# Two residual-and-norm passes folded into neighbouring attention and expert phases, and attention operands loaded by batch

### What is the reference?

```python
# x: (16, 256, 256), ctx: (16, 256, 256); 16 batches of 256 tokens, 16 heads
x = _layernorm(x + _L0_attn_ref(x, w_qkv, b_qkv, w_proj, b_proj))     # self attention, head size 16
x = _layernorm(x + _L0_xattn_ref(x, ctx, ctx, Wq, bq, Wk, bk, Wv, bv, Wu, bu))  # cross attention, head size 64
x = _layernorm(x + _L0_ffn_ref(x, router_w, expert_w1, expert_w2))    # top 2 of 8 experts
x = _layernorm(x + _L1_attn_ref(x, ...))                              # rwkv
x = _layernorm(x + _L1_xattn_ref(x, ctx, ctx))                        # window attention, no projection
x = _layernorm(x + _L1_ffn_ref(x, gate_w, gate_b, expert_w, expert_b)) # 8 dense experts, gated
```

### Which lines change?

- `post0` is gone. `phase_cross` loads the self attention's output and x for a batch, projects (4 matmuls, `project_head`), adds the residual, normalises, transposes (4 transposes, `turn_head`) and keeps the transposed batch on the chip. For batches after the first this is spread over the eight head pairs of the batch before.
- `post4` is gone. `phase_experts` transposes the window attention's output (8 transposes, `turn_rows`), adds x4, normalises and transposes back (8, `turn_columns`), one block ahead. Its expert weights are counted on a semaphore of their own.
- `phase_core` loads by batch, in four slots, three batches ahead, its constants first; the self attention's values are now stored unpadded and spread on GpSimd, as in `window`. The parts in DRAM are laid out by batch, so `phase_qkv` and `phase_rwkv` store each block in two halves (512-byte runs, where `phase_qkv` had 1 KB).
- In `phase_rwkv` the second indirect gather of a block is issued later. Several hardware loops of the engines are unrolled.

```diff
-
-    s = g % 2
+NLOAD = 6
+SLOTS = 4
+
+
+def load_batch(eng, q6, k6, qk_parts, n, loaded, pieces=range(NLOAD)):
+
+    s = n % SLOTS
     for piece in pieces:
-        first, count = ((0, 3), (0, 3), (3, 2), (3, 2), (5, 1), (5, 1), (0, 0))[piece]
+        first, count = ((0, 3), (3, 2), (5, 1))[piece // 2]
         rows = slice(first * DH, (first + count) * DH)
-        if piece == NLOAD - 1:
-            eng.dma_start(v[:, s], v_pad[g * 2 * S:(g + 1) * 2 * S, :].rearrange("(k p) c -> p k c", p=P))\
-                .then_inc(loaded[s], 16)
-        elif piece % 2 == 0:
+        if piece % 2 == 0:
             eng.dma_start(q6[rows, s].bitcast(F32),
-                          qk_parts[g, 0, Q_PARTS[first]].unsqueeze(1).broadcast_to([DH, count, H, S]))\
+                          qk_parts[n, 0, Q_PARTS[first]].unsqueeze(1).broadcast_to([DH, count, H, S // 2]))\
                 .then_inc(loaded[s], 16)
         else:
-            eng.dma_start(k6[rows, s].bitcast(F32), qk_parts[g, 1, 0:count].rearrange("a d h n -> d a h n"))\
+            eng.dma_start(k6[rows, s].bitcast(F32), qk_parts[n, 1, 0:count].rearrange("a d h n -> d a h n"))\
                 .then_inc(loaded[s], 16)
...
-                    sp.dma_start(qk_parts[pair, m // 2, :, m % 2 * 8:m % 2 * 8 + 8]
-                                 .rearrange("g a d h n -> (g d h) a n"), parts[:, s, m].bitcast(F32))\
-                        .then_inc(stored[s], 16)
+                    for half in range(2):
+                        sp.dma_start(qk_parts[2 * g + half, m // 2, :, m % 2 * 8:m % 2 * 8 + 8]
+                                     .rearrange("a d h n -> (d h) a n"),
+                                     parts[:, s, m, :, half * S:(half + 1) * S].bitcast(F32))\
+                            .then_inc(stored[s], 16)
                 wait_apart(sp, v_out, i * 4 + (s * 2 + 4), consts, 64)
-                sp.dma_start(v_pad[tok, :].rearrange("(t p) c -> p t c", p=P),
-                             vp[:, s].rearrange("p t h c -> p t (h c)")).then_inc(stored[s], 16)
-
-            paired(sp, NBLK, body)
+                sp.dma_start(v_rows[tok, :].rearrange("(t p) c -> p t c", p=P), vp[:, s]).then_inc(stored[s], 16)
+
+            for n in range(NBLK):
+                body(n // 2, n % 2, n == NBLK - 1)
...
+            def load_rows(n):
+                if n >= 2:
+                    sp.wait_ge(v_spread, n - 1)
+                sp.dma_start(vx[:, n % 2], v_rows[n * S:(n + 1) * S, :].rearrange("(k p) c -> p k c", p=P))\
+                    .then_inc(v_loaded[n % 2], 16)
             sp.dma_start(consts_f32[:, 4], ident_in).then_inc(consts, 16)
             if n_masks:
                 sp.dma_start(consts_f32[:, 0:4], window_masks.rearrange("a p n -> p a n")).then_inc(consts, 16)
+            load_batch(sp, q6, k6, qk_parts, 0, loaded)
+            load_rows(0)
+            load_batch(sp, q6, k6, qk_parts, 1, loaded)
+            load_rows(1)
+            load_batch(sp, q6, k6, qk_parts, 2, loaded)
 
             for n in range(B):
                 for j in range(QUADS):
-                    if n % 2 == 0 and n + 2 < B:
-                        sp.wait_ge(batch_done, n + 1)
-                        load_group(sp, q6, k6, v, qk_parts, v_pad, n // 2 + 1, loaded,
-                                   range(2 * j, min(2 * j + 2, NLOAD)))
-                        if j == 1 and v_rows is not None:
-                            load_rows(n // 2 + 1)
+                    if n + 3 < B:
+                        if j == 0:
+                            sp.wait_ge(batch_done, n + 1)
+                        if j < 3:
+                            load_batch(sp, q6, k6, qk_parts, n + 3, loaded, range(2 * j, 2 * j + 2))
+                    if j == 3 and n + 2 < B:
+                        load_rows(n + 2)
                     sp.wait_ge(o_ready, n * QUADS + j + 3)
                     for c in range(4):
                         h = 4 * j + c
...
-            def spread(g):
-                pool.wait_ge(v_set, 1)
-                pool.wait_ge(v_loaded, 16 * (g + 1))
-                if g >= 2:
-                    pool.wait_ge(batch_done, 2 * g - 1)
-                nc.gpsimd.tensor_copy(v[:, g % 2].rearrange("p t (h c) -> p t h c", c=32)[:, :, :, 0:DH],
-                                      vx[:].rearrange("p t (h c) -> p t h c", c=DH)).then_inc(v_spread, 1)
...
+                sp.dma_start(c[:, s], ctxT[:, tok].rearrange("(k p) n -> p k n", p=P)).then_inc(loaded[s], 16)
+
+            def load_head(n):
+                tok = slice(n * S, (n + 1) * S)
+                if n >= 2:
+                    sp.wait_ge(summed, n - 1)
+                sp.dma_start(a_T[:, n % 2], self_T[:, tok].rearrange("(k p) n -> p k n", p=P))\
+                    .then_inc(a_loaded[n % 2], 16)
+                sp.dma_start(x0[:, n % 2], x_in[tok, :].rearrange("(t p) c -> p t c", p=P)).then_inc(a_loaded[n % 2], 16)
+
+            def store_head(n):
+                sp.wait_ge(x1_done, n + 1)
+                sp.dma_start(x_out[n * S:(n + 1) * S, :].rearrange("(t p) c -> p t c", p=P), x1[:, n % 2])\
+                    .then_inc(x1_stored[n % 2], 16)
+            load_head(0)
+            sp.dma_start(wp[:], w_proj.rearrange("(k p) n -> p k n", p=P)).then_inc(consts, 16)
+            for t in range(2):
+                sp.dma_start(bp[:, t], b_proj.partition_broadcast(P)).then_inc(consts, 16)
             load(0, 0)
+            load_head(1)
             for dst, src in ((wq, Wq), (wk, Wk), (wv, Wv)):
...
 
+            def store_parts(n, a, k):
...
+                        load_head(n + 2)
+                    if p == 4 and n + 1 < B:
+                        store_head(n + 1)
+                    if p < 2 * 3 and n:
+                        store_parts(n - 1, *divmod(p, KD))
...
+            def project_head(n):
+                pe.wait_ge(a_loaded[n % 2], n // 2 * 32 + 32)
+                if n:
+                    pe.wait_ge(x_out_done, n)
+                for t in range(2):
+                    for k in range(KD):
+                        mm = nc.tensor.matmul(head_ps[:, t * D:(t + 1) * D], a_T[:, n % 2, k, t * P:(t + 1) * P],
+                                              wp[:, k], start=(k == 0), stop=(k == KD - 1))
+                mm.then_inc(a_done, 1)
+
+            def turn_head(n):
+                pe.wait_ge(x1_done, n + 1)
+                for k in range(KD):
+                    for t in range(2):
+                        mm = nc.tensor.transpose(head_ps[:, k * S + t * P:k * S + (t + 1) * P],
+                                                 x1[:, n % 2, t, k * P:(k + 1) * P], idt[:])
+                mm.then_inc(x1_turned, 1)
 
             def project_qk(m, s, p):
...
                     if not (last and p >= PAIRS - 2):
                         if p == PAIRS - 2:
-                            pe.wait_ge(loaded[1 - s], i * 32 + 32 * (s + 1))
+                            pe.wait_ge(loaded[1 - s], (i + s) * 16 + 16)
+                            pe.wait_ge(x_out_done, i * 2 + s + 2)
                         project_qk(m + 2, (s + (p + 2) // PAIRS) % 2, (p + 2) % PAIRS)
                     if not (first and p == 0):
                         turn(m - 1, (p + 1) % 2)
...
                         scores(m + 1, (p + 1) % 2)
                     if not (first and p == 0):
                         values(m - 1, (p + 1) % 2)
-
-            pe.wait_ge(loaded[0], 32)
+                    if p == 0 and not last:
+                        project_head(i * 2 + s + 1)
+                    if p == 4 and not last:
+                        turn_head(i * 2 + s + 1)
+
+            project_head(0)
+            turn_head(0)
+            pe.wait_ge(x_out_done, 1)
+            pe.wait_ge(loaded[0], 16)
             project_qk(0, 0, 0)
...
+            for n in range(B):
+                body(n // 2, n % 2, n == 0, n == B - 1)
...
+            def normalise_head(n):
+                act.wait_ge(shift_done, 2 * n + 2)
+                if n >= 2:
+                    act.wait_ge(x1_stored[n % 2], n // 2 * 16)
+                for t in range(2):
+                    op = nc.scalar.activation(x1[:, n % 2, t], r[:, t], ACT.Identity, bias=shift[:, t:t + 1],
+                                              scale=rstd[:, t:t + 1])
+                op.then_inc(x1_done, 1)
+
+            def copy_head(n):
+                act.wait_ge(x1_turned, n + 1)
+                nc.scalar.activation(x[:, n % 2], head_ps[:].rearrange("p (k n) -> p k n", k=KD), ACT.Copy)\
+                    .then_inc(x_out_done, 1)
...
                     if not (first and p == 0):
                         copy_out(i, s, p - 1)
+                    if p == 5 and not last:
+                        copy_head(i * 2 + s + 1)
                     if not (last and p == PAIRS - 1):
                         exps(m + 1, (p + 1) % 2)
+                    if p == 3 and not last:
+                        normalise_head(i * 2 + s + 1)
+            normalise_head(0)
```

(186 more changed lines are left out.)

210 lines of the change are left out of this document (114 added, 96 removed).

### What did one profiled run look like?

One profiled execution on the slowest core, in us unless ns is written; L12 is line 12 of the kernel. 1 busy time (PEld: TensorE's weight loads), 2 busy tenths in 40 slices (PEclk: granted clock), 3 DMA queues, 4 the chain that ended last, 5 costly groups with the idle time before them and its releaser, 6 DMA issues. The chain is left out here.

```text
span 3343.0 us, 53793 instructions
## 1 busy us (share of the span) xinstructions
PE 2750.3 (82%) x19330; PEld 2021.9 (60%) x19330; DVE 1538.9 (46%) x2973; ACT 1191.6 (36%) x2940; POOL 981.4 (29%) x1345
## 2 busy tenths in 40 slices
PE   8577754999999997885999998378785588865998
PEld 4344433777777776775999997145454366643443
DVE  3366654555555554334000000477674366654655
ACT  2377741545545554001222221233342377740000
POOL 5422222443333433212111110554543322220000
PEclk9799987999999999976999999689897799976999
DMA  7766626111111112664555554465662655544110
GB/s 253 167 114 114 114 89 195 39 43 40 47 38 45 43 40 71 215 225 139 188 176 187 176 187 141 107 130 134 144 132 70 107 102 102 102 127 135 38 56 32
DMA packets 251625, 384.95 MB, mean 115 GB/s; under 512 B 30520, under 2 KB 188736, under 8 KB 245280
## 3 DMA queue, kind: packets, MB, share of 16 engines
q1 hardware_dynamic: 225744, 339.40, 38.8%
q10 hardware_dynamic: 19200, 25.17, 2.1%
q0 software_dynamic: 6480, 17.70, 1.8%
HBM read 267.94 MB, written 114.23 MB: 114 GB/s over the span
## 5 line engine op out<-in xcount | busy, mean ns | idle before, releaser
L1091 POOL TENSOR_TENSOR cross_probs<-cross_probs,cross_rsum 128x1024 f32<-128x1024 f32 x128 | 242.5, 1895 | 480.8 <-DVE cross_rsum L1068 480.8
L1975 PEld LDWEIGHTS moe_hT_ps<-moe_xgT,moe_w 128*128 128x128 f32 x2272 | 267.5, 194 | 5.5 <-issue 2.0
L1975 PE MATMUL moe_hT_ps<-moe_xgT,moe_w 128*128 128x128 f32 x2272 | 268.1, 277 | 1.4 <-ACT moe_xgT L2020 1.4
L2155 DVE COPY moe_y<-moe_y_ps 128x256 f32<-128x256 f32 x71 | 30.2, 425 | 494.1 <-PE moe_y_ps L1986 494.1
L1986 PE MATMUL moe_y_ps<-moe_w,moe_hT 128*128 x1136 | 257.0, 379 | 0.6 <-DVE moe_y L2155 0.6
L1014 ACT ACTIVATE cross_probs<-cross_s_ps,cross_nmax 128x256 f32<-128x256 f32 x512 | 235.6, 475 | 3.9 <-DVE cross_nmax L1062 3.9
L2268 PE MATMUL ffn_y_ps<-ffn_w,ffn_xt 128*128 128x512 f32 x512 | 234.5, 613 | 2.5 <-issue 2.4
L2028 ACT ACTIVATE moe_hT<-moe_hT_ps 128x512 f32<-128x512 f32 x142 | 84.9, 598 | 406.8 <-PE moe_hT_ps L1975 406.8
L1986 PEld LDWEIGHTS moe_y_ps<-moe_w,moe_hT 128*128 128x128 f32 x1136 | 210.3, 190 | 26.7 <-issue 1.0
L466 DVE TENSOR_REDUCE window_nmax<-window_s_ps 128x4 f32<-128x1024 f32 x128 | 156.7, 1224 | 115.6 <-PE window_s_ps L389 115.6
L466 DVE TENSOR_REDUCE self_nmax<-self_s_ps 128x4 f32<-128x1024 f32 x128 | 154.1, 1204 | 112.1 <-PE self_s_ps L385 112.1
(11 more groups left out here) (258 smaller groups left out, 5697.4 us busy)
## 6 DMA issues: line engine op xcount, KB each, us to landing
moe_w<-in_w_T SPq DMA_DIRECT2D x79, 1024.0 KB, 5.0
scratch_cross_T<-cross_o_sb SPq DMA_DIRECT2D x128, 128.0 KB, 1.8
post_o<-scratch_cross_T SPq DMA_DIRECT2D x8, 2048.0 KB, 10.2
scratch_qk_parts<-qkv_parts SPq DMA_DIRECT2D x32, 384.0 KB, 2.6
scratch_x<-post_xo ACTq DMA_DIRECT2D x24, 512.0 KB, 3.5
scratch_rwkv_parts<-rwkv_parts SPq DMA_DIRECT2D x64, 192.0 KB, 3.1
scratch_y_sorted<-moe_y SPq DMA_DIRECT2D x71, 128.0 KB, 1.7
scratch_v_pad<-qkv_vp SPq DMA_DIRECT2D x8, 1024.0 KB, 5.5
```

Of the source, the lines that this page charges most:

```text
L1091: nc.gpsimd.tensor_tensor(probs[:, p % 2], probs[:, p % 2], rsum[:, p % 2].unsqueeze(2).broadcast_to([P, 4, S]), ALU.mult)\
L1975: mm = nc.tensor.matmul(hT_ps[:, j % 2, c, f * P:(f + 1) * P], w1[:, j % W1_BUFS, k, (4 * c + f) * P:(4 * c + f + 1) * P], xgT[:, j % 2, k ...
```

### How long did it take before?

| what | us |
|---|---|
| median of 3 runs | 3338.23 (3335.22 to 3354.95) |
| profiled execution, its own time / its span | 3344.96 / 3343.0 |

### What was predicted before the run?

Phases run in series, with cross and ffn bound by TensorE. 88.5 + 71 + 30 + 29 = 219 us gone, 24 + 15 + 19 + 10 + 10 + 5 = 83 us added, net 136 us less: 3200 us, range 3155 to 3250.

### Did it help?

The kernel now needs 4.9% less time.

The changed kernel took 3174.41 us (median of 4 runs, 3172.42 to 3175.18) against 3337.78 us (median of 4 runs), a ratio of 0.9505 with a 95% interval of 0.9474 to 0.9536. That is 163.4 us less, inside the predicted range and 26 us under the predicted 3200 us. The profiled execution took 3175.18 us, its span is 3173.4 us.

What follows compares the result with a forecast made beforehand.

Steps and rivals of the forecast that it cites:

- Two phases go, 88.5 and 71.2 us: Phases post0 and post4: both vanish as separate phases, removing 88.5 us and 71.2 us, though their work moves elsewhere.
- The head's work in cross: Cross: one batch's added projection and transposes lengthen it by about 1.6 us, 24 us over 15 batches.
- Imperfect interleaving, 10 us over both phases: Cross and ffn: imperfect interleaving of the in-order engine queues should cost 10 us more.
- The unhidden first batch, 14 us in cross and 5 us in ffn: Start of cross and ffn: the first batch or block runs in series, unhidden, adding 14 us and 5 us.
- The transposes of later blocks: Ffn: sixteen transposes for each of seven further blocks add 15 us.
- The load waits in self, 30 us: Self: TensorE waited 34.2 us for group loads; loading three batches ahead should remove about 30 us.
- The early start, 13 us in self and 16 us in window: Start of both core phases: half the bytes and constants first save 13 us in self, 16 in window.
- Spreading the values costs self 10 us: Self: spreading the values on GpSimd delays the split of the maxima that TensorE waits for, adding 10 us.
- Smaller packets in qkv, 5 us: Qkv: smaller packets add 5 us.
- The rival: Cross: 15 heads each stall TensorE 10 us, 150 us return, about 3350 us; within 1% 0.04, slower by over 1% 0.02.

### Why was the prediction right, and where its terms missed?

The prediction said that two whole phases go, that their work comes back inside phases bound by TensorE, and that the core phases stop waiting for loads: 219 us gone, 83 us added, 3200 us. The kernel took 3174.4 us, 163.4 us less than before (ratio 0.9505, 0.9474 to 0.9536). Direction and range held; several terms did not, and they partly cancelled. Cross grew by 77.4 us where its terms gave 38 us and at most 10 us of interleaving, 29 to 39 us too little. Against it stand 49 us of gain that the sum did not hold: 13.7 us in rwkv, 21.8 us in window beyond its earlier start, and 13.7 us in self (46.7 us where its terms gave 33). That the total came within 26 us of 3200 us is in part luck.

**Main cause.** The time fell in three places. Removing post4 took out 71.2 us and lengthened ffn by only 10.3 us; with that fold alone undone the kernel took 3238.1 us, 63.7 us more. The two core phases became 84.5 us shorter; with loads of two batches at once put back, but the first batch still alone in front and the values still apart, the kernel took 3234.1 us, 59.7 us more. The start gave most of the rest: TensorE began 17.6 us after the first load of self where it had been 27.0 us, and 17.9 us where it had been 32.8 us in window. The rwkv phase gave 13.7 us, from gathers that no longer stand in front of a product. Removing post0, the larger of the two phases at 88.5 us, gave only 11 us by the phase lengths; with it put back the kernel took 3183.2 us, 8.8 us more.

**Two phases go, 88.5 and 71.2 us: right.** Both are gone whole. In the old post4 TensorE had been busy for 30 of 71 us.

**The head's work in cross (the projection and transposes that post0 had done), about 1.6 us a batch and 24 us for 15 batches: mis-sized.** TensorE's work in cross grew by 38.7 us, of which the first batch's head, in front of everything, is 4.9 us (3.78 + 1.11), so about 33.8 us are left for the 15. The step that failed is the reading of a row. The prediction took a row with "x4" and 1.03 us for four float32 matmuls of the code, but it stood for two: the projections of the queries are 512 instructions and come from 256 matmuls, and the folded projection's four matmuls are eight instructions of 1.99 us:
```profile
565.68 1.99 PE L966 MATMUL cross_head_ps<-cross_wp,cross_a_T 128*128 128x256 f32 x8
540.83 0.66 PE L974 MATMUL cross_head_ps<-cross_idt,cross_x 128*128 128x128 f32 x4
```
Four transposes are four instructions. 1.99 + 0.66 is 2.65 us, and the records overlap a little: the 33.8 us over 15 heads are 2.3 us each. The Trainium skill's page "FP8 and Floating Point Precision", under "TensorE Precision Notes", says that true FP32 takes four passes through the array; as an estimate, 4 × 256 columns at 2.4 GHz are 0.43 us a matmul. The trace has 0.50 us here, which agrees roughly, and shows the work as two instructions.

**Imperfect interleaving, 10 us over both phases: too small.** In cross alone it was 26 us. 15.3 us were fifteen waits of 1.02 us in front of the projections of queries: the copy of the transposed head stood on ScalarE behind a copy that itself waited 3 us for TensorE. With those two copies swapped and nothing else changed, the kernel took 3159.8 us, 14.6 us less. A further 10.7 us are TensorE's wait for the transposed probabilities, 3.4 us before and 14.1 us after. In the trace VectorE does the head's sum and statistics (525.29 to 527.05 us) just before it copies the probabilities (from 526.97 us), and TensorE waits 0.72 us for them at 528.27 us. This last part is read from the trace alone; no run moved these operations. The queues were not full (VectorE 49% busy in cross): it is the place in the order that costs, and shares of busy time do not show it.

**The unhidden first batch, 14 us in cross and 5 us in ffn.** In cross it was 13.7 us (the first projection of queries 33.7 us after the phase's first load, not 20.0): TensorE's first work began at 23.2 us, behind the last of the constants, and from there the first head took 10.5 us. In ffn it was 10.5 us (the first expert product 30.3 us after it, not 19.7), twice its term. The transposes of later blocks, 15 us by the prediction, cost about 6 us: at a granted clock of 1.00 a block took 33.65 us before and 34.58 us after, and there are seven. On the whole, though, the outputs came every 34.6 us after and every 34.8 us before, since some blocks before ran at 0.91 or 0.95 and all steady blocks after at 1.00; TensorE also no longer waited for loads (5.8 us before). So ffn grew by 10.3 us where the prediction had 20 us without interleaving. Even this depends on the execution of the old phase, whose same code took 302.2, 307.8 and 312.8 us in three traces. That post4's removal paid is sure (63.7 us with it put back); how far ffn grew is not. Why the clock no longer dips is not shown.

**The load waits in self, 30 us: right in size, incomplete in mechanism.** The 34.2 us of TensorE's waits for group loads are gone. The prediction put it on loading three batches ahead. With a lead of two batches as before, but single batches, the kernel took 3173.0 us: the lead does nothing. What matters is the burst, the bytes issued together. In the kernel before a piece of queries or keys landed 13 to 15 us after its issue (median), after it 5 to 6 us. Putting only the values of self apart, in the kernel before, gave 5 us in self: the waits came back as waits for the maxima. In one of them the values' load landed 20.6 us after its issue, GpSimd stood 6.91 us in front of their spread, and the split of the maxima stood behind the spread. The Trainium skill's page "DMA: Bandwidth & Descriptors", under "Queues, rings and completion order", says that each DMA engine consumes a ring's descriptors in order; the traces agree, for the same load of a batch's values landed in 2.8 us (median) with single batches ahead of it and in 10.0 us with pairs.

**The early start, 13 us in self and 16 us in window: 9.4 and 15.0 us.** The prediction counted half the bytes and the constants first, and left out that the change puts a fill of 13.71 us on VectorE, in front of the cast that the first scores wait for. With the constants behind the first batch again the kernel took 3175.9 us and neither start moved: in both kernels the fill ends last, and with the constants behind, they land only 1.5 us after the first batch's last keys in self. In the changed kernel the first batch of self had landed at 119.4 us and TensorE began at 124.42 us, behind the fill. As an estimate from these rows, up to 5 us of self's start lie there, more than the 3.6 us by which the term missed; no run took the fill away.

**Spreading the values costs self 10 us: no cost shown.** The wait for the split maxima was 34.1 us in 56 waits before and 38.4 us in 63 after, 0.61 us each in both; where TensorE had waited for a group load before, as up to 206.96 us, it had no wait for the maxima right behind it, and now it has. **Window was left at its start.** It gave 22.8 us more than its 15.0: its wait for the maxima fell from 20.8 to 11.8 us, another wait from 6.6 to 0.8 us, and TensorE's busy time by 7.7 us over the steady part at a granted clock of 0.99 in place of 0.97. The row with a longest wait of 3.8 us for the maxima lay before the prediction, which used it only as a cost for self and did not ask what caused it in window. Self gained the same way: in its steady part from 0.92 to 0.98, 6.4 us less busy time for the same instructions. In both core phases fewer waits came with a higher granted clock, and with loads of two batches at once put back the waits grew and the clock of self fell again, from 0.94 to 0.90, which cost 11.2 us of TensorE's time.

**Rwkv: left out.** It gave 13.7 us. GpSimd had issued four gathers, about 5 us, between a block's scales and the product that TensorE waits for (2242.16 to 2247.3 us, the product at 2249.46 us). With the gathers back in their old place the kernel took 3187.1 us, 12.7 us more. **Smaller packets in qkv, 5 us: not seen.** The phase took 105.9 us, 1.6 us more, but with the stores in halves it took 103.7 to 105.9 us in eight traces, and with whole stores 103.0 and 104.2 us in two.

**The rival**, 10 us of stall for each of 15 heads and 3350 us, for the cross phase did not come: a head stalled TensorE by about 1.7 us (26 us over 15 heads). Its mechanism was real and its size a sixth.

### What carries over to other kernels?

Price a fold by what it does to the host phase, not by the phase removed: by the work that it puts on the host's tightest engine, by the first pass that nothing hides, and by what each moved operation stands in front of. Both hosts had a busy TensorE in their steady part (99% in cross, 96% in ffn). Cross took in 38.7 us of TensorE's work and 26 us of stalls, and 11 of 88 us were kept; in ffn TensorE was busy only 8.7 us longer, and about 61 of 71 us stayed. Count instructions of the row against operations of the code before using its time as a price. Of the stalls 14.6 us went when two copies were swapped, so look at the order inside each engine's queue as soon as a fold works.

When a wait for a load is seen, look at the time from issue to landing: small loads spread out were worth 60 us here, a longer lead nothing, and moving the late load to another semaphore only moved the wait. When a start does not answer to its loads, look for what else stands in front of it, as the fill on VectorE does here.

### What was not expected of the hardware?

- A float32 matmul of 128x256 shows as two instructions and 0.50 us; a float32 transpose of 128x128 as one and about 0.13 us a piece in a row of eight.
- The time from issue to landing of loads of keys is set by what is queued with them: 5.8 us (median, keys) with single batches, 11.5 us with pairs in the same layout, 15.0 us in groups before.
- The same 2560 instructions of TensorE in self were busy 252.5 us before and 245.7 us after, at a mean granted clock of 0.88 and 0.94, and 256.9 us at 0.90 with the loads in pairs: removing waits also brought back clock.
- The fill of 2x16384 bfloat16 values took 13.75 us on GpSimd and 13.71 us on VectorE. On VectorE it began only as GpSimd's own fill of the values ended: at 110.35 us in self (GpSimd 106.95 to 110.46 us) and at 2529.29 us in window (2525.89 to 2529.40 us). The profile names no releaser, and no run here shows why.
